# Edge sums of a graph layer: four 32-wide one-hot spans in the array's column quarters, in place of two 64-wide ones in its halves

### What is the reference?

```python
def _L0_gnn_ref(x, edge_src, edge_dst, edge_weight, eps, w1, b1, w2, b2):
    msgs = edge_weight[:, None] * x[edge_src]
    agg = jax.ops.segment_sum(msgs, edge_dst, num_segments=N)
    h = (1.0 + eps[0]) * x + agg
    h = jax.nn.relu(h @ w1 + b1)
    return h @ w2 + b2
...
xn = _layernorm(x, axis=-1)
x = x + _L0_gnn_ref(xn, src, dst, edge_weight, ...) + _L0_mix_ref(xn[None], ...)[0]
x = x + _L0_ffn_ref(_layernorm(x, axis=-1)[None], ...)[0]
```

### Which lines change?

A group becomes two tiles in place of four (`GS`), its one-hots 32 nodes wide in place of 64, and a round has four groups in place of two (`WINS`), one in each quarter of the array's columns. A round has the same eight tiles and the gathers are the same 416. There are 208 bases in place of 104, found by two transposes and two scalings in place of one of each, and `settle` adds four spans of 32 columns in place of two of 64, each after a load of its base and a wait for the add before. The path for edges that lie outside of a group's span (`residual`, which the data here don't need) goes on with 64-wide spans.

```diff
...
@@ -31,15 +31,19 @@
 FULL_G = EDGES // GE
 LAST_E = EDGES - FULL_G * GE
 WHOLE_G = FULL_G // 16 * 16
-W = 64
+GS = 2
+NS = ET // GS
+W = 32
+RW = 64
 PAIR = 2
+WINS = PAIR * G // GS
 NR = NG // PAIR
 RT = PAIR * G
 RING = 2
 DEEP = 5
 LEAD = 2
 RA = 12
-NWIN = -(-N // W)
+NWIN = -(-(N - W) // RW)
 HEADS = 8
 DK = D // HEADS
 EX, HID = 8, 512
...
@@ -128,21 +132,21 @@
-        gmin = piece(NG)[0:LANES, :]
-        gminT = piece(1)[0:NG, :]
-        gdiag = piece(NG)[0:NG, :]
+        gmin = piece(NS)[0:LANES, :].rearrange("p (g h) -> p g h", h=G // GS)
+        gminT = piece(G // GS)[0:NG, :]
+        gdiag = piece(NS)[0:NG, :].rearrange("p (g h) -> p g h", h=G // GS)
-        basef = sb("basef", [LANES, NG])
-        basei = sb("basei", [1, NG], I32)
+        basef = sb("basef", [LANES, NS])
+        basei = sb("basei", [1, NS], I32)
-        relq = sb("relq", [LANES, G])
+        relq = sb("relq", [LANES, GS])
...
@@ -917,7 +924,7 @@
                     src_cols, dst_cols, weight_cols = (bank[b][:, 0:ET].rearrange("p (j g) -> p g j", j=G) for b in (4, 6, 7))
                     dve.wait_ge(edge_cols_psum, 1)
                     link(dve.tensor_copy(dstf, dst_cols))
-                    dve.tensor_reduce(gmin, dstf, AX_X, ALU.min).then_inc(gmin_ready, 1)
+                    dve.tensor_reduce(gmin, dstf.rearrange("p g (h j) -> p g h j", j=GS), AX_X, ALU.min).then_inc(gmin_ready, 1)
                     dve.wait_ge(edge_cols_psum, 3)
                     dve.tensor_copy(srct[:].rearrange("p (g j) -> p g j", j=G), src_cols).then_inc(srct_ready, 1)
                     link(dve.tensor_copy(wt[:].rearrange("p (g j) -> p g j", j=G), weight_cols))
...
@@ -925,22 +932,25 @@
                     dve.wait_ge(const_ready, CONSTS + 1)
                     dve.tensor_copy(iotaB[:], iotaP[:])
                     dve.wait_ge(edge_psum, 1)
-                    link(dve.tensor_reduce(gminT, bank[5][0:NG, 0:LANES], AX_X, ALU.min))
-                    dve.tensor_scalar(gdiag, ident[0:NG, 0:NG], gminT, None, ALU.mult).then_inc(gdiag_ready, 1)
+                    link(dve.tensor_reduce(gminT, bank[5][0:NG, 0:G // GS * LANES].rearrange("p (h e) -> p h e", e=LANES), AX_X, ALU.min))
+                    for h in range(G // GS):
+                        ins = dve.tensor_scalar(gdiag[:, :, h], ident[0:NG, 0:NG], gminT[:, h:h + 1], None, ALU.mult)
+                    ins.then_inc(gdiag_ready, 1)
                 if part == 3:
                     dve.wait_ge(edge_psum, 2)
-                    dve.tensor_copy(basei[:], bank[5][0:1, P:P + NG])
-                    link(dve.tensor_copy(basef[:], bank[5][0:LANES, P:P + NG]))
-                    link(dve.tensor_tensor(rel[:], dstf, basef[:].unsqueeze(2).broadcast_to([LANES, NG, G]), ALU.subtract))
+                    dve.tensor_copy(basei[:], bank[5][0:1, 2 * P:2 * P + NS])
+                    link(dve.tensor_copy(basef[:], bank[5][0:LANES, 2 * P:2 * P + NS]))
+                    link(dve.tensor_tensor(rel[:].rearrange("p g (h j) -> p (g h) j", j=GS), dstf.rearrange("p g (h j) -> p (g h) j", j=GS),
+                                           basef[:].unsqueeze(2).broadcast_to([LANES, NS, GS]), ALU.subtract))
                     dve.tensor_reduce(relmax[:], rel[:].rearrange("p g j -> p (g j)"), AX_X, ALU.max).then_inc(relmax_ready, 1)
                 if part == 4:
                     dve.wait_ge(edge_psum, 3)
-                    link(dve.tensor_reduce(flagf[:, 0:1], bank[5][0:1, 256:256 + LANES], AX_X, ALU.max))
+                    link(dve.tensor_reduce(flagf[:, 0:1], bank[5][0:1, 0:LANES], AX_X, ALU.max))
                     dve.tensor_scalar(flagf[:, 1:2], flagf[:, 0:1], float(W), None, ALU.is_ge).then_inc(flag_ready, 1)
                     R = len(READY)
                     for c, g in enumerate(READY):
-                        ins = dve.tensor_reduce(flagf[:, 2 + c:3 + c], basef[0:1, g:NG], AX_X, ALU.min)
+                        ins = dve.tensor_reduce(flagf[:, 2 + c:3 + c], basef[0:1, g * (G // GS):NS], AX_X, ALU.min)
                     link(ins)
                     for c in range(R):
                         last_node = FIRST[c + 1] * TP - 1
...
@@ -979,11 +989,11 @@
                 n = round_no(q, k)
                 if k == 0:
                     dve.wait_ge(xnT_ready, len(PAIRS))
-                bases = [dve.value_load(basei[0:1, bass.ds(n * PAIR + h, 1)], min_val=0, max_val=N - 1) for h in range(PAIR)]
-                turned = bank[6 + k % 2][:, D:2 * D].rearrange("p (c h n) -> p c h n", c=KC, h=PAIR)
+                bases = [dve.value_load(basei[0:1, bass.ds(n * WINS + h, 1)], min_val=0, max_val=N - 1) for h in range(WINS)]
+                turned = bank[6 + k % 2][:, D:2 * D].rearrange("p (c h n) -> p c h n", c=KC, h=WINS)
                 dve.wait_ge(turned_psum, n + 1)
-                for h in range(PAIR):
-                    wait_from(dve, group_added, n * PAIR + h)
+                for h in range(WINS):
+                    wait_from(dve, group_added, n * WINS + h)
                     window = aggT[:, :, bass.ds(bases[h], W)]
                     dve.tensor_tensor(window, window, turned[:, :, h, :], ALU.add).then_inc(group_added, 1)
...
@@ -1234,13 +1244,15 @@
                         ins.then_inc(edge_cols_psum, 1)
                 if part == 1:
                     pe.wait_ge(gmin_ready, 1)
-                    pe.transpose(bank[5][0:NG, 0:LANES], gmin, ident[0:LANES, 0:LANES]).then_inc(edge_psum, 1)
+                    for h in range(G // GS):
+                        ins = pe.transpose(bank[5][0:NG, h * LANES:(h + 1) * LANES], gmin[:, :, h], ident[0:LANES, 0:LANES])
+                    ins.then_inc(edge_psum, 1)
                 if part == 2:
                     pe.wait_ge(gdiag_ready, 1)
-                    pe.matmul(bank[5][0:LANES, P:P + NG], ones[0:NG, 0:LANES], gdiag, start=True, stop=True).then_inc(edge_psum, 1)
+                    pe.matmul(bank[5][0:LANES, 2 * P:2 * P + NS], ones[0:NG, 0:LANES], gdiag.rearrange("p g h -> p (g h)"), start=True, stop=True).then_inc(edge_psum, 1)
                 if part == 3:
                     pe.wait_ge(relmax_ready, 1)
-                    pe.transpose(bank[5][0:1, 256:256 + LANES], relmax[:], ident[0:LANES, 0:LANES]).then_inc(edge_psum, 1)
+                    pe.transpose(bank[5][0:1, 0:LANES], relmax[:], ident[0:LANES, 0:LANES]).then_inc(edge_psum, 1)
             def gram_tiles(t0, t1):
...
@@ -1334,12 +1346,12 @@
                 n, r, b = round_no(q, k), slot_of(k), k % 2
                 pe.wait_ge(msg_in[r], (q * 2 + uses_of(k)) * (16 * RT))
-                wait_from(pe, group_added, (n - 1) * PAIR)
+                wait_from(pe, group_added, (n - 1) * WINS)
                 pe.wait_ge(onehot_ready, n + 1)
-                for j in range(G):
-                    for h in range(PAIR):
-                        ins = pe.matmul(bank[6 + b][h * W:(h + 1) * W, 0:D], onehot[:, b * RT + h * G + j, :], msg_at(r * RT + h * G + j),
-                                        start=(j == 0), stop=(j == G - 1))
+                for j in range(GS):
+                    for h in range(WINS):
+                        ins = pe.matmul(bank[6 + b][h * W:(h + 1) * W, 0:D], onehot[:, b * RT + h * GS + j, :], msg_at(r * RT + h * GS + j),
+                                        start=(j == 0), stop=(j == GS - 1))
                 ins.then_inc(group_psum, 1)
             def settle(q, k):
...
-                pe.wait_ge(group_added, READY[c] if c < len(READY) else NG)
+                pe.wait_ge(group_added, (READY[c] if c < len(READY) else NG) * (G // GS))
```

More of the change, by code:

```diff
@@ L109, in build @@
         late_msg = xnT[:].rearrange("p c n -> p (c n)")[:, 0:(DEEP - RING) * RT * D].rearrange("p (s d) -> p s d", d=D)
-        aggT = sb("aggT", [P, KC, N + W])
+        aggT = sb("aggT", [P, KC, N + RW])
         ring = sb("ring", [P, RING * RT * D])
@@ L303, in build, with wide_hot @@
         SPLIT = ((0, 112), (112, TP))
+        def wide_hot(j):
+            return onehot[:, j * (RW // W):(j + 1) * (RW // W), :].rearrange("p a n -> p (a n)")
         def msg_at(i):
@@ L700, in residual @@
                 with pool.If(wide == 1):
-                    with pool.Fori(0, NG) as g:
+                    with pool.Fori(0, NS) as g:
                         pool.wait_ge(r_idx, g + 1)
                         pool.sem_inc(turn, 1)
-                        for j in range(G):
+                        for j in range(GS):
                             pool.indirect_dma_start(out=msg[:, j, :], out_offset=None, in_=xn_rows,
@@ L802, in residual @@
                     act.wait_ge(group_psum, NR)
[L803 to L806, removed]
+                    act.activation(idxr[:, 0:GS], srct[:, 0:GS], ACT.Copy).then_inc(r_idx, 1)
+                    with act.Fori(1, NS) as g:
+                        act.wait_ge(r_psum, g * NWIN)
+                        act.activation(idxr[:, 0:GS], srct[:, bass.ds(g * GS, GS)], ACT.Copy).then_inc(r_idx, 1)
```

(40 more changed lines are left out.)

### Where does the old version spend its time?

One profiled execution on the slowest core, in us unless ns is written; L12 is line 12 of the kernel. 1 busy time (PEld: TensorE's weight loads), 2 busy tenths in 40 slices (PEclk: granted clock), 3 DMA queues, 4 the chain that ended last, 5 costly groups with the idle time before them and its releaser, 6 DMA issues.

```text
span 860.9 us, 13156 instructions
## 1 busy us (share of the span) xinstructions
PE 600.7 (70%) x3441; PEld 463.2 (54%) x3441; DVE 371.4 (43%) x1360; ACT 191.2 (22%) x512; POOL 526.6 (61%) x585
## 2 busy tenths in 40 slices
PE   1856668844764788838858997968579577778690
PEld 1734336721552567616647885657447266667580
DVE  5436245422256324323663333654426332343752
ACT  1661010000120212122312323312322042322230
POOL 2057777777775777777757777547777377321502
PEclk9978698955966789978779999989968799979896
DMA  7363347333343666473637867546655158544752
GB/s 210 101 215 104 108 126 280 104 105 108 106 146 95 226 201 198 125 228 111 201 106 234 247 196 231 171 133 188 195 159 184 53 158 250 172 131 155 229 179 79
DMA packets 71263, 140.92 MB, mean 164 GB/s; under 512 B 13924, under 2 KB 33568, under 8 KB 71048
## 3 DMA queue, kind: packets, MB, share of 16 engines
q0 software_dynamic: 26448, 72.26, 29.5%
q1 hardware_dynamic: 32344, 56.48, 20.4%
q10 hardware_dynamic: 12384, 11.15, 3.8%
HBM read 119.09 MB, written 20.74 MB: 162 GB/s over the span
## 4 chain that ended last, share of the span: by engine, by line
PE 34%; POOL 31%; issue 14%; DVE 9%; DMA 5%; ACT 3%; PEld 1%; DVEq 1%; PEldq 1%; SPq 1%; ACTq 0%; POOLq 0%
POOL ring L689 19%; PE bank L1484 11%; POOL xnT L689 10%; PE bank L1496 9%; PE bank L1341 4%; PE bank L1381 2%; POOL ue L711 2%; PE bank L1389 2%; PE bank L1472 1%; PE bank L1249 1%; DMA ue<-u_rows,tok_all 1%; DVE onehot L969 1%; DMA y_rows<-ye 1%; PE bank L1416 1%; DMA xres<-in_x 1%
## 5 line engine op out<-in xcount | busy, mean ns | idle before, releaser
L689 POOL DMA_INDIRECT ring<-xn_rows,srct x224 | 212.2, 947 | 110.5 <-issue 67.9
L689 POOL DMA_INDIRECT xnT<-xn_rows,srct x192 | 181.8, 947 | 58.5 <-issue 58.2
L969 DVE TENSOR_SCALAR onehot<-iotaP,rel,wt 128x64 f32<-128x64 f32 x416 | 99.5, 336 | 168.2 <-PE bank L1341 168.2
L1484 PE MATMUL bank<-xfTe,shared 128*128 128x128 f32 x1104 | 146.7, 290 | 13.4 <-DVE xfTe L1178 10.1
L1484 PEld LDWEIGHTS bank<-xfTe,shared 128*128 128x128 f32 x1104 | 141.9, 205 | 18.3 <-DVE xfTe L1178 16.1
L1496 PE MATMUL bank<-w2e,hT 128*128 x552 | 137.0, 393 | 17.4 <-DVE ye L1187 8.3
L860 ACT ACTIVATE hT<-bank,b1T 128x128 f32<-128x128 f32 x340 | 96.9, 368 | 207.2 <-PE bank L1484 179.5
L711 POOL DMA_INDIRECT ue<-u_rows,tok_all x85 | 80.6, 948 | 87.5 <-DVE tok_all L1165 62.1
L1496 PEld LDWEIGHTS bank<-w2e,hT 128*128 128x128 f32 x552 | 102.6, 196 | 33.8 <-issue 22.0
L1341 PE MATMUL bank<-ring,onehot 128*64 128x256 f32 x448 | 73.6, 486 | 48.7 <-DMA ring<-xn_rows,srct 48.7
L1178 DVE TENSOR_SCALAR xfTe<-bank,gammaT,betaT 128x128 f32<-128x128 f32 x170 | 61.7, 404 | 89.5 <-PE bank L1472 84.8
(11 more groups left out here) (180 smaller groups left out, 556.2 us busy)
## 6 DMA issues: line engine op xcount, KB each, us to landing
shared<-in_W SPq DMA_DIRECT2D x69, 512.0 KB, 5.1
y_rows<-ye ACTq DMA_DIRECT2D x85, 128.0 KB
w2e<-in_W SPq DMA_DIRECT2D x1, 4096.0 KB, 18.5
ring<-xn_rows,srct POOLq DMA_INDIRECT x224
xnT<-xn_rows,srct POOLq DMA_INDIRECT x192
out<-xres SPq DMA_DIRECT2D x25, 112.0 KB
xres<-in_x SPq DMA_DIRECT2D x2, 784.0 KB
xn_rows<-shared SPq DMA_DIRECT2D x2, 784.0 KB
```

Of the source, the lines that this page charges most:

```text
L689: pool.indirect_dma_start(out=msg_at(r * RT + j), out_offset=None, in_=xn_rows, in_offset=bass.IndirectOffsetOnAxis(ap=at(j), axis=0)).the ...
L969: ins = dve.tensor_scalar(onehot[:, k % 2 * RT + j, :], iotaP[0:LANES, 0:W], rel_flat[:, bass.ds(t + j, 1)], wt[:, bass.ds(t + j, 1)], ALU ...
L1484: ins = pe.matmul(bank[1 + k % 2][:, m * P:(m + 1) * P], w1s[:, k % S4, c, m * P:(m + 1) * P], xfTe[:, k % 2, c, :], start=(c == 0), stop= ...
```

### What were the times without the change?

| what | before |
|---|---|
| three runs, us | 870.66, 864.83, 869.68 |
| profiled execution: its time / its span, us | 862.61 / 860.9 |
| mean granted TensorE clock | 0.847 |
| busy us: TensorE matmul, weight load, VectorE, ScalarE, GpSimd | 600.7, 463.2, 371.4, 191.2, 526.6 |
| GpSimd's gathers of edge rows (L689), busy us, both targets | 212.2 and 181.8 |
| TensorE's edge sums (L1341), busy us, both sources | 73.6 and 61.9 |

### Faster or slower?

New time over old: 1.016, so slower.

The changed kernel takes 882.23 us (median of 5 runs, 876.63 to 882.97) against 869.68 us for the kernel before: a ratio of 1.016, 95% interval 1.0125 to 1.0195. By the medians it is 12.6 us slower, by the two profiled executions 14.0 us.

The account below looks back on a forecast made before the run. GpSimd's gathers were taken to pace the edge rounds, with TensorE the limit between expert tiles and where routing waits for it. Terms of -17 - 1 + 3 + 1 + 3 = -11 us gave 858.5 us, range 847 to 871.

Parts of the forecast that it names:

- The quarters overlap as the halves do, and about 17 us leave the chain: Edge sums on TensorE, 34 us of the chain: if four quarters overlap, a round's sums halve, removing about 17 us.
- The other 38 rounds give nothing, since gathers pace them: Rounds beyond the some 14 where TensorE is the limit: no gain, since their sums end before the next gathers land.
- Half-wide one-hots save a tenth, 1 us: One-hots of half the width save perhaps a tenth of 337 ns; with 1% of the span on the chain, 1 us.
- Four adds and two more loads cost perhaps 0.5 us a round, and count at the chunks' ends, 3 us: Half-size adds and base loads: perhaps 0.5 us a round, counting where graph matmuls await the last add, little elsewhere: 3 us.
- More bases at the start cost 1 us: At the kernel's start, the additional bases were to cost under 1 us, entered in the sum as 1 us.
- The way to slower was seen as quarters that don't overlap, or a lower clock: Quarters may not overlap beyond two, or TensorE gets the low clock longer, ending at 876 us; slower by over 1%: 0.10.
- Gathers and tiles' waits take back 3 us: GpSimd's gathers and expert tiles' waits take back 3 us, as a round ending sooner meets a gather that hasn't landed.

### Why was the prediction wrong?

The prediction was 858.5 us, range 847 to 871, with 0.10 on slower by over 1%; the kernel took 882.23 us. **The main cause of the slowdown is VectorE's side of a round: 104 more loads of a base into a register and twice as many adds. Put into the kernel before by itself, with TensorE's work untouched, it cost 3.4% (892.97 us beside 865.37), of which the loads alone were 2.1% and the adds alone 1.2% (each measured by itself). The shorter sums gave back about half.**

- *The quarters overlap as the halves do, and about 17 us leave the chain.* Right. A round's 16 instructions went from 1.95 to 1.07 us. With VectorE's side of the change alone the kernel stood at 1.034 of the kernel before, with the whole change at 1.016: the shorter sums, with the narrower one-hots and at the lower clock that came with them, gave some 1.8%, 15 us. With the sums done twice in the changed kernel the time rose by 1.4%, 12 us. So the term is right in kind and nearly in size. The Trainium skill, page "TensorEngine Tiling (Array Packing)", section "Theoretical Speedup", gives up to two times for a dimension of at most 64 and up to four for one of at most 32. The step of 1.8 between the two traces agrees with it.
- *The other 38 rounds give nothing, since gathers pace them.* The traces agree: the gathers are busy 394 us before and after and stay at 28 to 29% of the chain, and from 180 to 225 us the chain holds practically nothing but gathers and the gaps between them, before and after.
- *Half-wide one-hots save a tenth, 1 us.* Half of that for each one-hot: 320 ns in place of 337.
- *Four adds and two more loads cost perhaps 0.5 us a round, and count at the chunks' ends, 3 us.* This is the step that failed, twice over. The size: loads follow one another in VectorE's queue after 0.62 us, so the two more are 1.2 us, and in the round between expert tiles VectorE stood idle for 0.93 us before its adds, which then took 1.30 us. The place: it counts between expert tiles as well, since VectorE makes the next tile's operand only after the adds; TensorE waited for that operand 15.6 us in all after the change, 10.1 us before. And at the chunks' ends it is more than the whole 3 us: TensorE's wait for the adds before the graph matmuls went from 7.0 to 15.3 us in all, from 3.66 to 6.62 us before those of the last chunk, where two rounds' loads and adds follow one another with no one-hots between. The term was 3 us; alone it measured 1.034 x 865 - 865, about 29 us. In the profiled executions the loss appears on GpSimd: its idle time ahead of the gathers of tokens for the experts went from 87.5 to 100.8 us with the change, 13.3 of the 14.0 us, and to 116.6 us with the four loads and four adds put into the kernel before alone, 29.1 us more in a span 28.6 us longer.
- *More bases at the start cost 1 us.* Not seen: the first load of a base comes at 70.9 us after the change and at 72.0 us before it.
- *The way to slower was seen as quarters that don't overlap, or a lower clock.* Neither was the main cause, though the clock did fall (0.847 to 0.796). The changed kernel without the loads ran at 0.794 and took 858.23 us, less than the kernel before; with the sums done twice the clock was 0.837 and the time 891.75 us. What the low clock costs by itself was not isolated. In the changed kernel's trace one group of 16 expert matmuls took 3.53 us at a granted clock of 0.54 (the low level, 1.2 GHz, for nearly all of it) and others 1.78 us at 1.00 (2.4 GHz). The matmuls of the experts' first layer were busy 159.9 us in place of 146.7, but 158.2 us also in the run without the loads, which was faster than the kernel before; and the two layers' share of the chain did not grow (20% before, 18% after).
- *Gathers and tiles' waits take back 3 us.* Such waits did grow: TensorE's idle time until edge rows had landed, 67.1 us before, is 76.0 us after, 78.9 us with no loads and 65.4 us with the sums done twice. What this cost on the path was not separated. GpSimd's wait for the tables of tokens is 62.1 us before, 70.9 us after, 57.9 us with no loads and 81.8 us with the sums done twice, so it follows VectorE's side and the sums both.

The profile of before held the warning. It showed 104 loads, most of them hidden beneath the one-hots (VectorE's queue was 1% of the chain), and a hidden cost was taken as none. With the sums, one-hots, loads and adds of a round on two engines, the chain's share of VectorE (9%) said little of how near it was to setting the pace. With no loads at all the changed kernel is 0.55% faster than before; this fits a gain of 1.8% from the sums less 1.2% for the four adds, though the adds of that run are the cheaper ones at fixed addresses. Going from no loads to four in the changed kernel cost 2.2%, cheaper adds included, and going from two to four in the kernel before 2.1%. So in this sum the next two loads paid in full and the first two next to nothing, but the two figures come from different kernels, and at the last chunk's end two loads of a round, about 1.2 us, lay on the chain of the kernel before too.

The Trainium skill, page "TensorEngine Tiling (Array Packing)", section "PSUM Bottleneck", says that tiling speeds up TensorE but not the way out of PSUM, which may become the limit. This case agrees in kind: ScalarE's copy stayed at 384 to 385 ns, and the add that reads PSUM last went from 104 of 284 ns to 208 of 222 ns. The larger part of the loss, the loads, is not what that section speaks of.

### What carries over to other kernels?

When a change cuts one engine's work into more and smaller pieces, count what each piece costs the other engines, their queues included: a load of a register from memory has no busy time, but it has a duration in the trace, and it is free only as long as the engine has other work to be busy with. Add the loads and the work they hide under for one step, in each kind of stretch, and compare: 2 x 0.62 us fits under 1.9 us of one-hots, 4 x 0.62 us doesn't. Take the price of one from start to start, 0.62 us here, and not from the durations, which add up to 0.51 us. If such loads must multiply, moving them to a place with hardly a wait ahead gains nothing, as here. And look at the idle time of the engine that paces the kernel: in each profiled run it showed where the loss arrives, when one round alone looked even.

### What did the runs show of the hardware?

- Four quarters of the array's columns ran at 1.8 times the rate of two halves: 16 fp32 instructions of 256 columns in 1.07 us in place of 1.95 us at a granted clock of 1.00, and in 1.94 us in place of 3.68 us at 0.50. This held although they take turns over one PSUM bank.
- A register load whose address is known when the program is built still took 303 ns, and 183 and 23 ns for the two queue instructions behind it, and the next load started 0.62 us after it; the adds that used its register ran in 1.30 us for four, and in 0.98 us at fixed addresses.
- Less work on TensorE lowered the granted clock without other changes: 0.837 to 0.849 with the sums done twice, 0.788 to 0.796 with them done once. With the loads taken out as well it was 0.790 to 0.804.
